# Set-up of binary weights and small tables, spread over ScalarE, VectorE and GpSimd

## The diff under test

The binary weights' loads (`fw1raw`, `fw2raw`) move ahead of the second sequence and get a semaphore of their own; the raw tables move to another buffer (`wraw`). ScalarE loads one function table and sums the sizes before its step 0. VectorE takes the signs before its step 0 (`signs`), multiplies and subtracts after step 0 (`signed_scales`) and adds after step 1 (`lay_out`). The copies out of PSUM go to ScalarE after step 1, without the table load in that step. GpSimd casts the small tables and splits the bias row, and does its set-up ahead of the power for sequence 2. PE's order changes, two products go to another PSUM bank, and the waits for the results move to their users. The loads of sequences 2 and 3 stand between the small loads, each behind a wait.

```diff
         at = SETUP_AT
-        fw1raw, at = carve(at, HC, D)
-        fw2raw, at = carve(at, H)
-        wraw4, at = carve(at, 4, D)
...
         absjunk, at = carve(at, 2, H)
-        brows, at = carve(at, P)
-        et, at = carve(at, D)
-        ltri, at = carve(at, HD)
+        def raw(at, *shape):
+            n = math.prod(shape)
+            v = wraw[:, at:at + n]
+            return (v.rearrange("p (a b) -> p a b", b=shape[1]) if len(shape) == 2 else v), at + n
+        at = 0
+        fw1raw, at = raw(at, HC, D)
+        fw2raw, at = raw(at, H)
+        wraw4, at = raw(at, 4, D)
+        brows, at = raw(at, P)
+        et, at = raw(at, D)
+        ltri, at = raw(at, HD)
+        assert at <= WE
...
         def _(sp):
-            for i in range(2):
-                sp.dma_start(xres[:, T * i:T * i + T, :], xrows[i]).then_inc(x_loaded[i], 16)
+            sp.dma_start(xres[:, 0:T, :], xrows[0]).then_inc(x_loaded[0], 16)
+            sp.dma_start(fw1raw, fw1.rearrange("(c p) d -> p c d", p=P)).then_inc(fload, 16)
+            sp.dma_start(fw2raw, fw2).then_inc(fload, 16)
+            sp.dma_start(xres[:, T:2 * T, :], xrows[1]).then_inc(x_loaded[1], 16)
...
             later = [
-                (fw1raw, fw1.rearrange("(c p) d -> p c d", p=P)),
-                (fw2raw, fw2),
...
                 sp.dma_start(dst, src).then_inc(mload, 16)
+            sp.wait_ge(x_loaded[0], 16)
+            sp.dma_start(xres[:, 2 * T:3 * T, :], xrows[2]).then_inc(x_loaded[0], 16)
...
                 sp.dma_start(dst, src).then_inc(wload, 16)
-            with sp.Fori(1, B // 2) as j:
+            sp.wait_ge(x_loaded[1], 16)
+            sp.dma_start(xres[:, 3 * T:4 * T, :], xrows[3]).then_inc(x_loaded[1], 16)
+            with sp.Fori(2, B // 2) as j:
...
                 pool.wait_ge(wload, 16 * SMALL)
+                pool.tensor_copy(iota8[:, :], iota8i[:, :])
+                pool.tensor_scalar(ecap[:, :], ecapi[:, :], float(CAP), None, ALU.mult).then_inc(cast_done, 1)
...
                                    base=HD - 1, pattern=[[HD, NH], [0, HD]], channel_multiplier=-1).then_inc(lmask, 1)
+                pool.wait_ge(cast_done, 1)
+                pool.tensor_copy(carry[:, :], ecap[:, :]).then_inc(cast_done, 1)
+                pool.tensor_copy(fb2part[:, 0, :], fb2bc[:, :]).then_inc(rows_done, 1)
+                pool.wait_ge(rows_done, 1)
+                pool.tensor_copy(fb2rows[0:1, :], fb2part[0:1, 0, :]).then_inc(rows_done, 1)
+                pool.wait_ge(rows_done, 2)
+                pool.tensor_tensor(fb2rest[:, 0, :], fb2bc[:, :], fb2part[:, 0, :], ALU.subtract).then_inc(rows_done, 1)
+                pool.wait_ge(rows_done, 3)
+                pool.tensor_copy(fb2part[:, 1, :], fb2rest[:, 0, :]).then_inc(rows_done, 1)
+                pool.wait_ge(rows_done, 4)
+                pool.tensor_copy(fb2rows[32:33, :], fb2part[32:33, 1, :]).then_inc(rows_done, 1)
+                pool.wait_ge(rows_done, 5)
+                pool.tensor_tensor(fb2rest[:, 1, :], fb2rest[:, 0, :], fb2part[:, 1, :], ALU.subtract)                    .then_inc(rows_done, 1)
+                pool.wait_ge(rows_done, 6)
+                pool.tensor_copy(fb2rows[64:65, :], fb2rest[64:65, 1, :]).then_inc(rows_done, 1)
+                pool.wait_ge(rows_done, 7)
...
                     ln_power(pool, 1, j)
+                if at_setup(i):
+                    lay_out()
...
                     ln_power(pool, 0, i + 1)
-                if at_setup(i):
-                    lay_out()
...
-            def lay_out():
-                act.wait_ge(wload, 16 * SMALL)
+            def sums_of_sizes():
+                act.wait_ge(fload, 32)
...
                 act.activation(absjunk[:, 1, :], fw2raw, ACT.Abs, accum_out=absum[:, HC:HC + 1]).then_inc(abs_done, 1)
+            def lay_out():
+                act.wait_ge(setup_T, 2)
+                act.activation(wcT[:, :], ps[5][:, 3 * D:4 * D], ACT.Copy).then_inc(setup_copied, 1)
+                act.wait_ge(setup_T, 3)
+                act.activation(lblockT[:, :], ps[4][:, 256:256 + P], ACT.Copy).then_inc(setup_copied, 1)
+                act.activation(bcol[:, :], ps[4][:, 0:NBR], ACT.Copy)
+                act.activation(etT[:, :], ps[4][:, 128:128 + NE], ACT.Copy)
+                act.activation(wqkvT[:, :], ps[5][:, 0:3 * D], ACT.Copy).then_inc(setup_copied, 1)
+                act.wait_ge(setup_T, 4)
+                act.activation(lwc[:, :], ps[1][:, 0:D], ACT.Copy).then_inc(setup_copied, 1)
+                act.wait_ge(setup_T, 5)
+                act.activation(bw1T[:, :], ps[6][:, :], ACT.Copy).then_inc(setup_copied, 1)
+                act.wait_ge(setup_T, 6)
+                act.activation(bw2T[:, :, :].rearrange("p c d -> p (c d)"), ps[7][:, :], ACT.Copy).then_inc(setup_copied, 1)
+                act.wait_ge(setup_T, 7)
+                act.activation(wproj[:, :], ps[1][:, 0:D], ACT.Copy).then_inc(setup_copied, 1)
...
                     m, v = i - 1, 1 - u
-                    act.preload_act_table_set("natural_log_exp_and_others")
+                    if not at_setup(i):
+                        act.preload_act_table_set("natural_log_exp_and_others")
...
+            act.preload_act_table_set("natural_log_exp_and_others")
+            sums_of_sizes()
...
                 pe.wait_ge(lmask, 2)
+                pe.transpose(ps[4][:, 256:256 + P], lblock[:, :, :].rearrange("p h d -> p (h d)"), ident[:, :]).then_inc(setup_T, 1)
                 pe.wait_ge(setup_copied, 1)
-                pe.transpose(ps[4][:, 256:256 + P], lblock[:, :, :].rearrange("p h d -> p (h d)"), ident[:, :]).then_inc(setup_T, 1)
+                pe.matmul(ps[1][:, 0:D], lblock[:, :, :].rearrange("p h d -> p (h d)"), wcT[:, :], start=True,
+                          stop=True).then_inc(setup_T, 1)
...
                 last.then_inc(setup_T, 1)
-                pe.wait_ge(setup_copied, 5)
-                pe.matmul(ps[5][:, 0:D], lblock[:, :, :].rearrange("p h d -> p (h d)"), wcT[:, :], start=True, stop=True)\
-                    .then_inc(setup_T, 1)
-                pe.wait_ge(setup_copied, 6)
-                pe.matmul(ps[6][:, 0:D], lblockT[:, :], lwc[:, :], start=True, stop=True).then_inc(setup_T, 1)
-                pe.wait_ge(setup_copied, 7)
-                pe.wait_ge(rows_done, 5)
+                pe.wait_ge(setup_copied, 4)
+                pe.matmul(ps[1][:, 0:D], lblockT[:, :], lwc[:, :], start=True, stop=True).then_inc(setup_T, 1)
...
                     after(pe, f_x, i - 1)
+                    if isinstance(i, int) and i == 0:
+                        pe.wait_ge(rows_done, 7)
...
                 if live(i - 2):
+                    if isinstance(i, int) and i == 2:
+                        pe.wait_ge(setup_copied, 7)
...
         def _(dve):
-            def lay_out():
-                dve.wait_ge(abs_done, 1)
-                dve.tensor_scalar(nalpha[:, 0:HC], absum[:, 0:HC], -1.0 / D, None, ALU.mult)
-                dve.tensor_scalar(nalpha[:, HC:HC + 1], absum[:, HC:HC + 1], -1.0 / H, None, ALU.mult)
-                fw = [fw1raw.rearrange("p c d -> p (c d)"), fw2raw]
+            fw = [fw1raw.rearrange("p c d -> p (c d)"), fw2raw]
+            def signs():
+                dve.wait_ge(fload, 32)
...
                 last.then_inc(sign_done, 1)
+            def signed_scales():
+                dve.wait_ge(abs_done, 1)
+                dve.tensor_scalar(nalpha[:, 0:HC], absum[:, 0:HC], -1.0 / D, None, ALU.mult)
+                dve.tensor_scalar(nalpha[:, HC:HC + 1], absum[:, HC:HC + 1], -1.0 / H, None, ALU.mult)\
+                    .then_inc(scale_done, 1)
+                dve.wait_ge(scale_done, 1)
...
                                          ALU.mult, ALU.subtract).then_inc(sign_done, 1)
+            def lay_out():
...
                 last.then_inc(sign_done, 1)
-                dve.wait_ge(consts, 3)
-                dve.tensor_copy(fb2part[:, 0, :], fb2bc[:, :]).then_inc(rows_done, 1)
-                dve.wait_ge(rows_done, 1)
-                dve.tensor_copy(fb2rows[0:1, :], fb2part[0:1, 0, :])
-                dve.tensor_tensor(fb2rest[:, 0, :], fb2bc[:, :], fb2part[:, 0, :], ALU.subtract).then_inc(rows_done, 1)
-                dve.wait_ge(rows_done, 2)
-                dve.tensor_copy(fb2part[:, 1, :], fb2rest[:, 0, :]).then_inc(rows_done, 1)
-                dve.wait_ge(rows_done, 3)
-                dve.tensor_copy(fb2rows[32:33, :], fb2part[32:33, 1, :])
-                dve.tensor_tensor(fb2rest[:, 1, :], fb2rest[:, 0, :], fb2part[:, 1, :], ALU.subtract)\
-                    .then_inc(rows_done, 1)
-                dve.wait_ge(rows_done, 4)
-                dve.tensor_copy(fb2rows[64:65, :], fb2rest[64:65, 1, :]).then_inc(rows_done, 1)
-                dve.tensor_copy(iota8[:, :], iota8i[:, :])
-                dve.tensor_scalar(ecap[:, :], ecapi[:, :], float(CAP), None, ALU.mult).then_inc(cast_done, 1)
-                dve.wait_ge(cast_done, 1)
```

(26 more changed lines are left out.)

## What the kernel has to compute

```python
x = x + L0_attn(layernorm(x))    # W1, W2, W3: softplus(x @ W1 + b1), x @ W2 + b2, x @ W3 + b3
x = x + L0_ffn(layernorm(x))     # binary weights, 128 -> 512 -> 128
x = x + L1_attn(layernorm(x))    # Wq, Wk, Wv, Wc, Ltri
x = x + L1_ffn(layernorm(x))     # 8 experts, top 2 of expert_tokens

def binarize(w):                 # L0_ffn: w1 is 512 x 128, w2 is 128 x 512
    alpha = mean(abs(w), axis=1, keepdims=True)
    bw = alpha * sign(w)
    return w + (bw - w)
def L0_ffn(x):
    return gelu(x @ binarize(w1).T + b1) @ binarize(w2).T + b2
def L1_attn(X):                  # ends with these two steps
    Y = per_head(Lm @ Lm.T, Y)   # Lm is Ltri, lower triangle
    return Y @ Wc.T
```

## Where the time went without the edit

| what | value |
|---|---|
| time, median of 3 runs | 1106.86 us (1105.52 to 1108.99) |
| the profiled execution's own time | 1105.3 us |
| its span in the profile | 1103.7 us |
| PE busy | 1042.5 us (94%) |
| VectorE (DVE) busy | 856.2 us (78%) |
| ScalarE (ACT) busy | 557.1 us (50%) |
| GpSimd (POOL) busy | 564.4 us (51%) |
| chain that ended last | PE 79%, DVE 8%, ACT 4%, issue 3%, POOL 3%, DMA 2% |

### Profiler output for the unedited kernel

How to read it: one execution, slowest core, us unless ns; L and a number is a source line. 1 busy time by engine, 2 the same in 40 slices (tenths; PEclk the granted TensorE clock), 3 DMA queues, 4 the chain that set the end, 5 groups by cost and what they waited for, 6 DMA issues and landing times.

```text
span 1103.7 us, 25600 instructions
## 1 busy us (share of the span) xinstructions
PE 1042.5 (94%) x7495; PEld 903.5 (82%) x7495; DVE 856.2 (78%) x2777; ACT 557.1 (50%) x1263; POOL 564.4 (51%) x623
## 2 busy tenths in 40 slices
PE   2699999999999999889899999999999999999994
PEld 1477776666666666689899999999999999999994
DVE  5799996699999999967567686776776776776663
ACT  2488887445545545444344454454544444544442
POOL 3233332447888887756544545445445444444343
PEclk8699999999999999899999999999999999999998
DMA  5100000001111111434332433324233323322221
GB/s 154 42 1 0 0 1 0 1 20 49 42 56 53 39 53 51 122 75 94 89 47 40 93 54 48 84 41 91 48 51 74 49 50 73 52 30 30 30 29 15
DMA packets 76434, 54.43 MB, mean 49 GB/s; under 512 B 7925, under 2 KB 70601, under 8 KB 76361
## 3 DMA queue, kind: packets, MB, share of 16 engines
q0 software_dynamic: 26176, 26.89, 14.3%
q1 hardware_dynamic: 50184, 26.66, 8.9%
HBM read 26.90 MB, written 26.62 MB: 48 GB/s over the span
## 4 chain that ended last, share of the span: by engine, by line
PE 79%; DVE 8%; ACT 4%; issue 3%; POOL 3%; DMA 2%; DVEq 0%; POOLq 0%; ACTq 0%; SPq 0%
PE ps L1249 11%; PE ps L1251 11%; PE ps L1250 11%; PE ps L1161 9%; PE ps L1114 4%; PE ps L1069 3%; PE ps L1241 3%; PE ps L1274 3%; PE ps L1243 3%; PE ps L1242 3%; PE ps L1276 3%; PE ps L1275 3%; PE ps L1149 2%; PE ps L1022 2%; PE ps L1230 1%
## 5 line engine op out<-in xcount | busy, mean ns | idle before, releaser
L1249 PE MATMUL ps<-g1h,wh 128*128 128x256 f32 x1072 | 314.4, 293 | 3.0 <-ACT region L963 2.2
L1251 PE MATMUL ps<-g1h,wl 128*128 128x256 f32 x1072 | 302.5, 282 | 0.0
L1250 PE MATMUL ps<-g1l,wh 128*128 128x256 f32 x1072 | 302.1, 282 | 0.0
L758 POOL DMA_INDIRECT out_dram<-region,ids_cur x134 | 212.7, 1588 | 150.2 <-DVE region L1694 111.8
L1249 PEld LDWEIGHTS ps<-g1h,wh 128*128 128x128 f32 x1072 | 202.4, 189 | 4.5 <-issue 2.4
L1250 PEld LDWEIGHTS ps<-g1l,wh 128*128 128x128 f32 x1072 | 202.9, 189 | 0.0
L1251 PEld LDWEIGHTS ps<-g1h,wl 128*128 128x128 f32 x1072 | 202.3, 189 | 0.0
L711 POOL DMA_INDIRECT dispatched<-xrow,idx x128 | 131.4, 1026 | 50.5 <-issue 31.8
L968 ACT ACTIVATE region<-ps,ebias 128x256 f32<-128x256 f32 x67 | 31.9, 476 | 240.9 <-PE ps L1276 240.9
L957 ACT ACTIVATE region<-ps,ebias 128x256 f32<-128x256 f32 x268 | 113.0, 475 | 70.1 <-PE ps L1243 69.6
L1161 PE MATMUL ps<-region,tri 128*128 128x512 f32 x256 | 122.0, 599 | 2.0 <-DVE region L1489 1.5
(11 more groups left out here) (213 smaller groups left out, 2382.1 us busy)
## 6 DMA issues: line engine op xcount, KB each, us to landing
region<-dispatched SPq DMA_DIRECT2D x67, 132.0 KB
wraw<-in_L_ffn_W_dram POOLq DMA_DIRECT2D x24, 256.0 KB, 4.0
dispatched<-padrow SPq DMA_DIRECT2D x36, 132.0 KB
xres<-in_L_attn_x_dram SPq DMA_DIRECT2D x16, 256.0 KB, 2.9
out_dram<-xres SPq DMA_DIRECT2D x16, 256.0 KB, 2.4
wraw<-in_L_ffn_W_dram POOLq DMA_DIRECT2D x6, 512.0 KB, 4.2
out_dram<-region,ids_cur POOLq DMA_INDIRECT x134, 3.4
dispatched<-xrow,idx POOLq DMA_INDIRECT x128, 2.4
```

Of the source, the lines that this page charges most:

```text
L758: pool.indirect_dma_start(out=out, out_offset=bass.IndirectOffsetOnAxis(ap=ids_cur[:, s:s + 1], axis=0), in_=yout[:, s, :], in_offset=None ...
L1249: pe.matmul(bank, wh[p][:, at2:at2 + P], g1h[:, k, :], start=(k == 0), stop=False)
L1250: pe.matmul(bank, wh[p][:, at2:at2 + P], g1l[:, k, :], start=False, stop=False)
L1251: last = pe.matmul(bank, wl[p][:, at2:at2 + P], g1h[:, k, :], start=False, stop=(k == EC - 1))
```

## A guess before measuring

The kernel was taken as bound by latency where the change acts, not by engine throughput: 14.8 + 1.3 - 0.8 - 1.0 - 0.5 = 13.8 us gained, besides 0.7 us for PE's clock. Forecast 1092.3 us, range 1088 to 1099.

## Measured

Faster: a run takes 1.3% less time than it did.

The changed kernel takes 1091.18 us (median of 4 runs, 1089.14 to 1093.96) beside 1106.19 us for the kernel before in the same comparison: 15.0 us less by the medians. The ratio, 0.9872 with a 95% interval of 0.985 to 0.9893, makes it 14.2 us (11.8 to 16.6). The profiled execution took 1089.14 us, its span is 1087.5 us.

A forecast was written before the change was run, and what follows sets the result against it.

The forecast's parts named there:

- The size of the stretch: From ScalarE's end of the first block's logarithms (18.34 us) to VectorE's first output (33.14): 14.8 us, nearly all off the path.
- sum of 13.8 us: Opening gain: 14.8 stretch + 1.3 table load - 0.8 signs - 1.0 scales - 0.5 GpSimd.
- The table load: ScalarE's table load at 15.10 us (1.28 us) goes from the path, counted as 1.3 us.
- The opening: VectorE's early work: signs (2.0 us) in a 1.61 us wait cost 0.5 to 1 us, scales (2.1 us) 1 us more.
- The last addition: VectorE's last set-up addition, 1.3 us, runs while ScalarE still computes logarithms.
- GpSimd's set-up: GpSimd's new work, estimated at 4 us, ahead of the power for block 2, may cost up to 1 us.
- The copies: ScalarE's nine copies, after 18 us, should hide beside VectorE's first output and normalization, which took 5.3 us.
- The clock: PE's granted clock, 0.60 in the old stretch and near 0.50 until 50 us, may partly recover: 0.7 us counted.
- Behind the opening: The later stages are a steady sequence that starts earlier by as much as the opening gains.
- The strongest way to the other side: Small loads land near 30 us, GpSimd's block 2 power waits, opening held up: 1109 us; slower by over 0.3%: 0.02.

## Review

### Why the prediction was right, and where its steps missed

Predicted were 1092.3 us, measured 1091.18. The main cause: VectorE's long set-up stood, with ScalarE's sums before it and PE's transposes inside it, between the logarithms of sequence 0 and VectorE's first output (its first step on block 1's result). The change spreads that work over earlier waits and other engines, and the output starts at 18.39 us instead of 33.14. With sums and signs, bias row and casts, and copies all put back alone, it starts at 28.07 us and the time goes from 1091.18 to 1100.07 us; with ScalarE's table load back as well it starts at 29.47 us, with the signs behind the sums too at 31.48 us (1102.86 us).

*The size of the stretch.* The prediction took 14.8 us, from the end of the logarithms (18.34 us) to the output, as removed. The start moved by 14.75 us: 14.80 of the stretch, 0.60 as the logarithms now end at 17.74, less 0.65 between these and the output. The prediction's sum of 13.8 us was 0.95 too low against that: it had the logarithms end 0.5 us later and they ended 0.60 earlier, it charged 0.5 us for GpSimd that was not paid, and it left out the 0.65 us behind the logarithms.

*The table load,* counted as 1.3 us, measured 1.40 us when it was put back with the three moves undone and the loads in their new order. With the old order, in which VectorE's wait for a load covered part of it, about 0.6 us is the estimate. The Trainium skill, page "ScalarE: Activation LUTs", section "What ACT_TABLE_LOAD costs", gives about 1283 ns for the load and with a drain about 2.66 us for every switch to a different set. The trace agrees with the first (1.28 us) and not with the second: at a switch of the kernel before from the gelu set, between two activations that did not wait, the load started 0.02 us after the activation before it ended and the next one 1.30 us after the load's start (chain that ended last: start, us, what; L843 is the load).

```profile
51.01 0.59 ACT xnT L823
51.62 1.28 ACT L843
52.92 0.64 ACT region L846
```

*The opening.* Signs and scales were counted as 1.8 us of delay. This is a step that was mis-sized: with both, and ScalarE's sums, put back behind step 1 the logarithms of sequence 0 ended only 0.84 us earlier (16.90 for 17.74). The weights landed at 6.07 us, ahead of the 6.5 to 7.5 that were expected (6.56 us in one of the experiments), and the signs delayed the first normalization by 0.40 us.

*The last addition* of VectorE's set-up was to run while ScalarE computes logarithms. It did not quite: it took 1.51 us from 16.95 us, and the output followed 0.65 us after the logarithms' end. So VectorE has no slack there, and the bias row and casts put back alone cost their full 2.05 us. The Trainium skill, page "SBUF — State Buffer", section "SBUF: two separate sides", says that a VectorE operation with two SBUF inputs and a GpSimd operation that reads SBUF block each other on a shared port. The trace agrees: the same addition took 1.29 us before, with GpSimd idle beside it, and 1.51 us with GpSimd splitting the bias row; with that split back on VectorE it took 1.28 us, and GpSimd's power beside it 1.38 us, where it took 1.01 us before.

*GpSimd's set-up,* estimated at 4 us with up to 1 us of cost, took 4.9 us (13.74 to 18.61 us) and cost nothing by its place: its power for sequence 2 ended at 20.05 us, before VectorE could use it at 20.37.

*The copies* were to hide behind VectorE's first output: they did, ending at 23.49 us, while VectorE took the output, the normalization and the statistics.

*The clock is the step that failed.* The prediction counted 0.7 us on the thought that with a shorter gap PE's granted clock, at 0.50 to 0.60 (0.50 is 1.2 GHz, 1.00 is 2.4) from about 22 us on, would partly come back. The first eight block-2 products did take less, 5.53 us for 6.17, and the clock shows 0.50 for some 3.4 us in place of 27. But the runs tie neither the fall to the gap nor the products' time to the clock. In the changed kernel no wait of PE between 12 and 30 us is longer than 1.63 us, and yet the clock shows 0.50 just inside these products (busy time by stretch: PE, PE's weight loads, VectorE, ScalarE, GpSimd, then PE's granted clock, DMA share, GB/s):

```profile
30.00:32.00 2.00, 2.00 (x4) 0.78 (x3) 2.00 (x5) 1.13 (x2) 1.09 (x1) 0.50 0.49 145
```

With the three moves put back PE waited 5.38 and 4.55 us on end, the clock shows 1.00 from 20 to 50 us, and the same eight products took 6.01 us:

```profile
20.00:30.00 10.00, 2.93 (x12) 2.63 (x12) 8.85 (x29) 0.00 (x0) 0.00 (x0) 1.00 0.57 166
30.00:40.00 10.00, 5.43 (x17) 4.03 (x18) 9.24 (x39) 5.16 (x7) 4.45 (x4) 1.00 0.20 58
40.00:50.00 10.00, 9.87 (x47) 6.26 (x46) 6.20 (x32) 7.18 (x11) 2.70 (x3) 1.00 0.01 2
```

With the table load and the signs behind the sums put back as well, the clock shows 0.59 and 0.50 between 20 and 40 us, and they take 5.35 us. Over the six experiments they took 5.35 to 6.10 us, in no order that the column gives. Single products of the eight lasted 0.59 to 1.22 us (the median 1.06 before and 0.88 in the changed kernel), so what differs is how many were long. What sets that is open, and that 0.64 us came where 0.7 was counted is luck as far as these runs show.

*Behind the opening* the lead was to stay. It does: 15.03 us at the first block-2 product, 15.8 at the last sum, 16.3 at the first expert product, 16.2 in the span. The strongest way to the other side, late small loads, which would have held up GpSimd's power for block 2, did not occur: GpSimd's set-up, which waits for them, began at 13.74 us.

### What to carry to other kernels

Look at the opening of a pipeline for one engine's program that holds every other engine for a single time, and price it by the gap it opens on the chain, not by its share of busy time: 6.5 us less of VectorE's busy time gave 15 us here. Split such work by what each step really needs (signs need the weights, not their sums: 2.0 us), put each part into a wait that the trace shows, and drop a table load where the table is already there and nothing else is waited for at that point. Before counting a wait as a hiding place, check by the timeline which of two engines ends last there: 0.65 us of VectorE's last addition found no wait to run in.

### What the runs showed that was not expected

- PE's eight 128x160 products for sequence 1 took 2.50 us in the changed kernel and 1.35 us with the copies on VectorE, both from about 16 us on and both in a stretch whose granted clock is shown as 1.00. The four-transpose groups for the weights likewise took 1.06 and 0.60 us. The copies put back alone took 2.7 us, with the other moves undone 3.8 us, and these 1.1 us go with PE's speed. The column alone does not tell how fast short groups of products run.
- The chain of waits of the changed kernel goes through loads of x from 11.21 to 20.64 us, though VectorE's normalization, from which it goes back, waits in the program for GpSimd's power and for no load, and VectorE was busy right up to it. With the copies on VectorE the load that it names ends at 23.22 us, again just ahead of VectorE's instruction. The timeline, with the waits in the program, is the better guide there.
- Single parts of 2 to 4 us at the first output (2.70, 3.64 and 2.05 us) were 1.9 to 2.4 us by the medians, within the intervals of the times; only starts in the trace tell them apart.
